# Two causal attentions with heads of 8: rebuilt in groups of four heads, with other layernorms

### Which function is being tuned?

```python
def layernorm(x):
    m = jnp.mean(x, axis=-1, keepdims=True)
    v = jnp.var(x, axis=-1, keepdims=True)
    return (x - m) / jnp.sqrt(v + 1e-05)

def attention_a(x):                      # "a": plain causal attention, H = 16, d = 8
    q, k, v = split(x @ in_proj_w.T + in_proj_b)
    scores = einsum('bqhd,bkhd->bhqk', q, k) * d ** (-0.5)
    scores = where(j > i, -inf, scores)
    return einsum('bhqk,bkhd->bqhd', softmax(scores), v) @ out_proj_w.T + out_proj_b

def attention_b(x):                      # "b": a second score of tanh'd queries and keys
    scores = einsum('bhid,bhjd->bhij', Q, K) / sqrt(8)
    QJ = einsum('bhid,hde->bhie', tanh(Q), J_attn)
    scores = scores + lambda_attn * einsum('bhie,bhje->bhij', QJ, tanh(K))
    scores = where(causal, -inf, scores)
    return einsum('bhij,bhjd->bhid', softmax(scores), V) @ Wo.T + bo

x = x + attention_a(layernorm(x))
x = x + butterfly_ffn(layernorm(x))
x = x + attention_b(layernorm(x))
x = x + butterfly_ffn(layernorm(x))
x = x + diagonal_attention(layernorm(x))
x = x + quantised_ffn(layernorm(x))
x = x + wide_attention(layernorm(x))     # 16 heads of 64
x = x + quantised_ffn(layernorm(x))
```

### What does the change do?

The parts in DRAM and the stacked rows are gone. Four heads form a group, each on 32 of the 128 partitions: its float32 queries and keys are projected with repeated, scaled weights, and GpSimd splits them into float16 parts in place (24 rows of parts and two rows for the shift in a; two operands in b). Score and maximum matmuls work on 32 rows each, two heads to a pair of PSUM banks, so that one VectorE reduce gives the maxima of two heads and one ScalarE exponential covers two heads. The work is cut into units (a group of heads, 512 queries), 16 for each attention, of 160 maximum steps and 160 score steps. A plan made ahead puts one of each, and one small piece of other work, into a slot. In a slot TensorE issues score pair, maximum pair, score pair, maximum pair, then in one block the four weighted sums of the step before, then the small piece. Score and maximum pairs share a ring of three pairs of banks; bank 6 takes the sums, bank 7 the small pieces. Division is done in SBUF behind each unit. A new phase at the start computes power-of-two scales. The layernorm is pipelined by 512 tokens, spreads its inverse root as two float16 parts, and calls the functions of ScalarE's next table ahead of need. Some loads are regrouped.

```diff
+                sp.dma_start(dst, src).then_inc(sig.sem, 16)
+                n_loads[sig] += 1
+
+            for name in ("a_in", "b_q", "b_k", "b_j", "cols"):
+                load(w[name][:, :], dram[name], early)
+            load(w["lam"][:, :], dram["lam"].partition_broadcast(P), early)
             sp.dma_start(w["XT"][:, :], dram["x_t"]).then_inc(fed.sem, 16)
-            for name in ("a_in", "a_out", "b_q", "b_k", "b_v", "b_o", "c_q", "c_k", "c_v", "c_o", "f_exp", "f_con",
-                         "d_qk", "d_v", "d_o", "cols"):
-                load(w[name][:, :], dram[name])
-            load(w["f_bexp"][0:1, :], dram["f_bexp"])
...
+ROOT_UNIT = 128.0
...
+def layernorm(k, w, src, dst, then=None):
...
                     for t in range(CH * c, CH * (c + 1)):
-                        mm = nc.tensor.matmul(ps[:, VARB, t:t + 1], sq[:, t * P:(t + 1) * P], w["mean"][:, 0:1],
+                        mm = nc.tensor.matmul(ps[:, VARB + c, t:t + 1], sq[:, t * P:(t + 1) * P], w["mean"][:, 0:1],
                                               start=True, stop=True)
-                mm.then_inc(var_in.sem, 1)
-
-                pe.wait_ge(inverted.sem, inverted.base + 1)
+                    mm.then_inc(var_in.sem, 1)
+
                 for c in range(CH):
+                    pe.wait_ge(inverted.sem, inverted.base + 3 * (c + 1))
                     for t in range(CH * c, CH * (c + 1)):
-                        mm = nc.tensor.matmul(ps[:, c, (t % CH) * P:(t % CH + 1) * P], rs[:, t:t + 1].broadcast_to([P, P]),
-                                              w["ident"][:, :], start=True, stop=True)
+                        at = slice((t % CH) * P, (t % CH + 1) * P)
+                        nc.tensor.matmul(ps[:, c, at], rh[:, t:t + 1].broadcast_to([P, P]), w["identh"][:, :],
+                                         start=True, stop=False)
+                        mm = nc.tensor.matmul(ps[:, c, at], rl[:, t:t + 1].broadcast_to([P, P]), w["identh"][:, :],
+                                              start=False, stop=True)
                     mm.then_inc(spread.sem, 1)
 
             @block.scalar
             def _(act):
+                nc.scalar.activation(spare[:, :], w["eps"][:, 0:1], ACT.Sqrt)
                 for c in range(CH):
                     act.wait_ge(centred.sem, centred.base + c + 1)
                     nc.scalar.activation(sq[:, chunk(c)], xc[:, chunk(c)], ACT.Square).then_inc(squared.sem, 1)
...
+                def finish(c):
+                    dve.wait_ge(spread.sem, spread.base + c + 1)
+                    nc.vector.scalar_tensor_tensor(dst[:, chunk(c)], xc[:, chunk(c)], 1.0 / ROOT_UNIT, ps[:, c, :],
+                                                   ALU.mult, ALU.mult)
+
                 for c in range(CH):
                     dve.wait_ge(mean_in.sem, mean_in.base + c + 1)
                     nc.vector.tensor_tensor(xc[:, chunk(c)], src[:, chunk(c)], ps[:, c, :],
                                             ALU.subtract).then_inc(centred.sem, 1)
-                dve.wait_ge(rooted.sem, rooted.base + 1)
-                nc.vector.reciprocal(rs[:, :], sd[:, :]).then_inc(inverted.sem, 1)
                 for c in range(CH):
-                    dve.wait_ge(spread.sem, spread.base + c + 1)
-                    nc.vector.tensor_tensor(dst[:, chunk(c)], xc[:, chunk(c)], ps[:, c, :], ALU.mult)
-    for s in (mean_in, centred, squared, spread):
+                    tiles = slice(c * CH, (c + 1) * CH)
+                    done = inverted.base + 3 * c
+                    dve.wait_ge(rooted.sem, rooted.base + c + 1)
+                    nc.vector.reciprocal(rs[:, tiles], sd[:, tiles]).then_inc(inverted.sem, 1)
+                    dve.wait_ge(inverted.sem, done + 1)
+                    nc.vector.tensor_scalar(rh[:, tiles], rs[:, tiles], ROOT_UNIT, None, ALU.mult).then_inc(inverted.sem, 1)
+                    dve.wait_ge(inverted.sem, done + 2)
+                    nc.vector.scalar_tensor_tensor(rl[:, tiles], rs[:, tiles], ROOT_UNIT, rh[:, tiles], ALU.mult,
+                                                   ALU.subtract).then_inc(inverted.sem, 1)
+                    if c >= 2:
+                        finish(c - 2)
+                finish(CH - 2)
+                finish(CH - 1)
...
-def narrow_attention(k, w, dram, kind, work=None):
...
+def narrow_scales(k, w):
...
+GROUPS = H // LANES
+SPREAD_UNIT = 1024.0
+
+
+def narrow_plan(kind):
+
+
+    units = [(j, c) for j in range(GROUPS) for c in (range(CH) if j % 2 == 0 else reversed(range(CH)))]
+    m_steps = [(u, i, kc) for u, (j, c) in enumerate(units) for i in range(CH) for kc in range(c + 1)]
+    s_steps = [(u, t) for u, (j, c) in enumerate(units) for t in range(CH * (c + 1))]
+    needs = {u: [("build", side, j, x) for side, upto in (("q", [c]), ("k", range(c + 1))) for x in upto]
+             for u, (j, c) in enumerate(units)}
...
+    while s_next < len(s_steps) or after["out"] < CH:
+        s = len(slots)
+        m_now, s_now, x_now = [], [], None
+        if m_next < len(m_steps):
+            u = m_steps[m_next][0]
+            if all(done(x_at, name, s - 2) for name in needs[u]):
+                m_now.append(m_next)
+                m_next += 1
+        for extra in range(2):
+            if s_next < len(s_steps) and (extra == 0 or s % EXTRA_EVERY == 0 and s_now and m_next < len(m_steps)):
+                u, t = s_steps[s_next]
+                if extra and t == 0:
+                    break
+                if done(x_at, ("turn", u), s - 2) and done(x_at, ("v", t // CH), s - 1):
+                    s_now.append(s_next)
+                    s_next += 1
...
+        slots.append((m_now, s_now, x_now))
...
+EXTRA_EVERY = 6
...
+def narrow_attention(k, w, kind, work=None):
...
+    RING, PRING, CTXB, XB = 3, 3, 6, 7
+    ring, xs = [], []
+    for m_now, s_now, x_now in slots:
+        first, rest = s_now[0:1], s_now[1:]
+        ring += [("s", 2 * n) for n in first] + [("m", 2 * m) for m in m_now]
+        ring += [("s", 2 * n + 1) for n in first] + [("m", 2 * m + 1) for m in m_now]
+        ring += [("s", 2 * n + p) for n in rest for p in range(2)]
+        if x_now is not None:
+            xs.append(x_now)
+    number = {entry: e for e, entry in enumerate(ring)}
+    x_number = {entry: e for e, entry in enumerate(xs)}
...
+                def entry(name):
+
+                    e = number[name]
+                    if e >= RING:
+                        who, n = ring[e - RING]
+                        out = exped if who == "s" else max_out
+                        pe.wait_ge(out.sem, out.base + n + 1)
+                    return pair(name)
+
+                def score(n, p):
+
+                    u, j, c, t, q0, m = s_piece(n)
+                    out, b = entry(("s", 2 * n + p)), j % 2
+                    if t == 0 and p == 0:
+                        pe.wait_ge(took_v.sem, took_v.base + taken_like(("turn", u)))
+                    keys, queries = slice(t * P, (t + 1) * P), slice(q0, q0 + m)
+                    masked = t >= CH * c
+                    operands = [(main["k"], main["q"])] if kind == "a" else [(pure["k"], pure["q"]), (main["k"], main["q"])]
+                    for x, (kt, qt) in enumerate(operands):
+                        for i, l in enumerate((2 * p, 2 * p + 1)):
+                            mm = nc.tensor.matmul(out[:, i, 0:m], kt[rows(l), b, keys], qt[rows(l), b, queries],
+                                                  start=(x == 0), stop=(not masked and x == len(operands) - 1),
+                                                  tile_position=(LANE * l, 0))
+                    if masked:
+                        for i in range(2):
+                            mm = nc.tensor.matmul(out[:, i, 0:P], w["identb"][:, :], w["mask_kq"][:, :], start=False,
+                                                  stop=True)
+                    mm.then_inc(scored.sem, 1)
+
+                def maxima(n, x):
+
+                    u, j, c, tile, kc, m = m_piece(n)
+                    out, b, p = entry(("m", 2 * n + x)), j % 2, 1 - x
...
+                    source = main if kind == "a" else pure
+                    masked = kc == c
+                    for i, l in enumerate((2 * p, 2 * p + 1)):
+                        mm = nc.tensor.matmul(out[:, i, 0:m], source["q"][rows(l), b, tile * P:(tile + 1) * P],
+                                              source["k"][rows(l), b, kc * BANK:kc * BANK + m], start=True,
+                                              stop=not masked, tile_position=(LANE * l, 0))
+                    if masked:
+                        for i in range(2):
+                            mm = nc.tensor.matmul(out[:, i, m - P:m], w["identb"][:, :], w["mask_qk"][:, :], start=False,
+                                                  stop=True)
+                    mm.then_inc(max_in.sem, 1)
+
+                def apply(n):
+
+                    u, j, c, t, q0, m = s_piece(n)
```

(153 more changed lines are left out.)

889 lines of the change are left out of this document (440 added, 449 removed).

### What did one profiled run look like?

How to read it: one execution, slowest core, us unless ns; L and a number is a source line. 1 busy time by engine, 2 the same in 40 slices (tenths; PEclk the granted TensorE clock), 3 DMA queues, 4 the chain that set the end, 5 groups by cost and what they waited for, 6 DMA issues and landing times. The chain is left out here.

```text
span 3801.7 us, 48410 instructions
## 1 busy us (share of the span) xinstructions
PE 3340.1 (88%) x18383; PEld 1218.2 (32%) x18383; DVE 2608.1 (69%) x3841; ACT 2023.1 (53%) x2756; POOL 1430.0 (38%) x1000
## 2 busy tenths in 40 slices
PE   3999999639999987688888786999999999999987
PEld 2333333313333334111111153333333333333334
DVE  3777777357777763799999934766666666666623
ACT  1455555214555542699999731555454554555533
POOL 0144432010111110000000001888888888888870
PEclk7899999769999997555555586999999999999998
DMA  3111110031001100212111000100000000000000
GB/s 110 48 46 40 53 34 11 24 97 31 26 17 39 30 14 22 52 14 18 15 17 16 4 1 14 28 15 15 15 14 15 18 25 15 15 15 14 15 1 11
DMA packets 72084, 97.08 MB, mean 26 GB/s; under 512 B 49325, under 2 KB 51373, under 8 KB 70830
## 3 DMA queue, kind: packets, MB, share of 16 engines
q1 hardware_dynamic: 61038, 80.31, 9.1%
q0 software_dynamic: 10816, 13.68, 1.4%
HBM read 53.94 MB, written 19.01 MB: 19 GB/s over the span
## 5 line engine op out<-in xcount | busy, mean ns | idle before, releaser
L1393 POOL TENSOR_TENSOR wi_acc<-wi_acc,wi_pr 128x1024 f32<-128x1024 f32 x448 | 1054.3, 2353 | 148.8 <-ACT wi_pr L1587 102.4
L601 DVE TENSOR_REDUCE na_pmax<-ps 128x1 f32<-128x512 f32 (+2 forms) x1360 | 761.1, 606 | 250.6 <-PE ps L514 163.4
L591 ACT ACTIVATE na_pr<-ps 128x1024 f32<-128x1024 f32 (+7 forms) x768 | 591.2, 775 | 595.4 <-PE ps L480 479.5
L1642 DVE TENSOR_REDUCE wi_pmax<-ps 128x1 f32<-128x512 f32 x1024 | 658.6, 686 | 353.4 <-PE ps L1465 352.5
L1587 ACT ACTIVATE wi_pr<-ps,d_undo 128x1024 f32<-128x1024 f32 x512 | 562.3, 1113 | 591.2 <-PE ps L1423 556.1
L962 PE MATMUL ps<-di_qs,di_ks 72*128 72x512 bf16 x1024 | 528.6, 620 | 85.9 <-ACT ps L990 28.2
L973 DVE TENSOR_REDUCE di_m_head<-ps 128x1 f32<-128x1024 f32 x512 | 580.6, 1211 | 15.1 <-PE ps L962 15.1
L990 ACT ACTIVATE ps<-ps,di_m_head 128x1024 f32<-128x1024 f32 x512 | 557.1, 1091 | 21.6 <-DVE di_m_head L973 21.5
L511 PE MATMUL ps<-na_ks,na_qs 96*128 96x512 bf16 (+3 forms) x1366 | 451.4, 365 | 104.2 <-DMA na_ks<-k_parts 103.0
L1437 PE MATMUL ps<-wi_pr,wi_v 128*64 128x512 f32 x2048 | 494.4, 603 | 1.2 <-ACT wi_pr L1587 1.2
L463 POOL DMA_DIRECT2D num_den<-na_us x256 | 138.8, 575 | 932.6 <-ACT na_us L582 930.6
(11 more groups left out here) (252 smaller groups left out, 3051.2 us busy)
## 6 DMA issues: line engine op xcount, KB each, us to landing
wi_qq<-wi_high SPq DMA_DIRECT2D x32, 256.0 KB, 4.3
na_qs<-q_parts SPq DMA_DIRECT2D x54, 96.0 KB
na_ks<-k_parts SPq DMA_DIRECT2D x54, 96.0 KB
q_parts<-na_qp SPq DMA_DIRECT2D x9, 512.0 KB
k_parts<-na_kp SPq DMA_DIRECT2D x9, 512.0 KB
bf_tu<-f_up POOLq DMA_DIRECT2D x9, 512.0 KB, 4.7
bf_td<-f_down POOLq DMA_DIRECT2D x9, 512.0 KB, 5.4
di_qs<-dq_parts SPq DMA_DIRECT2D x144, 32.0 KB
```

Of the source, the lines that this page charges most:

```text
L591: nc.scalar.activation(pr[:, n % RING, 0:m], src, ACT.Exp).then_inc(exped.sem, 1)
L601: nc.vector.tensor_reduce(pmax[:, j:j + 1], ps[:, MAXB[j % len(MAXB)], 0:m], AX.X, ALU.max).then_inc(max_out.sem, 1)
L1393: nc.gpsimd.tensor_tensor(part, so_far, pr[:, n % RING, :], ALU.add).then_inc(summed.sem, 2 if t == 1 else 1)
L1642: nc.vector.tensor_reduce(pmax[:, 2 * j + n:2 * j + n + 1], bank(e + n), AX.X, ALU.max).then_inc(took_v.sem, 1)
```

### How long did it take before?

| | us |
|---|---|
| time, median of three runs (3793.08 to 3801.1) | 3798.43 |
| the profiled execution's own time | 3803.41 |
| its span | 3801.7 |

### Faster or slower?

The edit hardly moved the run time (+0.24%).

The changed kernel takes 3807.25 us (median of seven runs, 3802.27 to 3810.14) against 3798.36 for the kernel before on the same chip, also of seven runs: a ratio of 1.0024, 95% interval 1.0013 to 1.0036. It is slower by a little, and the forecast 270 us are not there.

The account below looks back on a forecast made before the run. It took each attention slot's chain through three ring entries as the bound, with VectorE's and ScalarE's floors not reached. Attentions gain 250, layernorms and loads 30, new scales cost 10: 3798 - 270 = 3528 us, range 3390 to 3700.

Parts of the forecast that it names:

- The rebuilt attentions: Narrow attentions a and b: both together to take about 1,060 us, a gain of 250.
- one price: Both attention loops: about 2.85 us a slot, some 175 slots giving 500 us for a; b 530.
- 0.3 us for a small piece: In each attention slot: a small piece takes 0.3 us, counted within the 2.85 us.
- the right chain: Attention slot: second maxima wait for the first exponential, sums stand behind them in TensorE's order; about 2.85 us.
- Sums forecast at 0.75 us: Attention slot: the weighted sums take 0.75 us, or 0.64 for 1024 scores.
- the exponential, forecast at 0.9 on average: Attention slot: ScalarE's exponential takes 0.9 us on average, up to 1.03 us.
- VectorE's floor: Narrow attention: 320 reduces at up to 1.21 us, 336 us plus 30 for small pieces; not reached.
- ScalarE was forecast 320: Narrow attention: 320 exponentials at up to 1.03 us, about 290 us plus 30; not reached.
- The rival, the half clock: Attention loops: TensorE falls to half clock, slot 4.3 us, kernel about 4,020; strongest way to slower, slower in all 0.14.
- The rest: Outside the attentions: layernorms and loads gain 30 us, the new scales cost 10.

### Why was the prediction wrong?

The kernel was forecast 270 us faster, at 3528 us (3390 to 3700), with 84% for faster. It measured 3807.25, a ratio of 1.0024 [1.0013, 1.0036]: outside the range and on the other side.

The terms used here: the new plan has 186 slots in a and 190 in b. A bare slot holds one score step, one maximum step and no small piece, and does not follow a slot with two score steps. A second step is a second score step in one slot. A small piece is a projection, a turn, a division or an output that rides along in a slot.

**The main cause.** The rebuilt attentions were to take 1,060 us and took 1,404 (1,348 before), because the forecast gave every slot one price, 2.85 us in a and 3.03 in b, and slots with more than the bare work cost far more. The slots with a second step and the slots behind them were 194 us over the price; slots with a small piece beside scores and maxima 115 us; the start and the end of each attention 48 us. Slots with scores alone gave 11 back, and bare slots and slots with maxima alone came within 3 us in all. Of the two main parts the small pieces are the one that stays: without second steps the attentions still took 1,352 us, 292 over the forecast, and 205 of that were in the slots with a piece.

**The failed step: one price for every slot, with 0.3 us for a small piece and nothing for a second step.**

*The small pieces, mis-sized.* The sum put 0.3 us on every slot. With a piece in 89 of 186 slots of a that is about 0.6 us a piece, an estimate. Beside scores and maxima a piece made a slot of 4.42 us where a bare one took 2.90, and 4.74 against 3.14 in b: 1.5 to 1.6 us a piece. Most of it is not the clock: with full clock throughout it was 4.01 against 2.81, and 4.48 against 2.97. For a projection the timeline of ScalarE shows how:

```profile
290.45 0.69 ACT L797 ACTIVATE na_stage<-ps,na_nb_k 128x512 f32<-128x512 f32 x1 [1.53 <-PE ps L695]
291.04 2.11 ACT L776 ACTIVATE na_pr<-ps,n_undo 128x1024 f32<-128x1024 f32 x2
294.68 0.69 ACT L797 ACTIVATE na_stage<-ps,na_nb_q 128x512 f32<-128x512 f32 x1 [1.53 <-PE ps L695]
```

ScalarE waits 1.53 us for TensorE to finish the sums and then the projection behind them, drains it, and only then starts the next exponential. The piece's matmul and its 0.69 us of draining both lie in the loop: slots of this kind follow one another at 4.23 us here. With the sums and the piece both moved ahead of the second maxima in TensorE's order the kernel took 3846.04 us, against 3732.37 with the sums alone moved.

*The second steps, not priced at all.* The plan puts a second score step into 19 slots of a and 20 of b; the forecast only counted slots. Such a slot and the next take 10.4 us in a and 11.3 in b, against 5.8 and 6.3 for two bare ones of full width. Four exponentials run in a row, 4.13 us, and two blocks of sums behind them; half clock is in it too, about 197 of the 423 us of these slots. Without second steps, with each plan three slots longer, the kernel took 3747.54 us, 1.3% less than the kernel before. So they cost some 60 us of the 279 that the forecast missed by, and not 194: most of their overrun moved to other slots, where more pieces now stood beside scores and maxima (119 slots instead of 70) and the clock was no better (492 us at half instead of 536). With the sums moved ahead of the second maxima it took 3732.37, 1.8% less than the kernel before, and 53 us of that gain were in the slots behind a second step.

**The bare slot: the right chain, and some luck in the number.** Fill, exponential, second maxima, sums, next fill is the chain that the timeline shows. But the 2.85 us held 0.3 for a piece; a bare slot should have been 2.55 in a and averaged 2.90, or 2.81 at full clock. Sums forecast at 0.75 us took 0.99 at full width, and the exponential, forecast at 0.9 on average, 0.98. Too little for the chain and a piece's price on slots that have none cancelled each other. The Trainium skill, ScalarE: Activation LUTs, section What ACT_TABLE_LOAD costs, says that each one-column pointer operand of an activation adds about 93 ns. The full-width exponential now has such a scale, and went from 1025 to 1112 ns, 87 ns more, so the trace agrees.

**VectorE's floor: right.** Forecast 366 us for a, it was busy 366.3. ScalarE was forecast 320 and busy 331. Neither sets the pace of the whole attention, though VectorE is full, 4.9 to 5.0 of 5 us, where slots with maxima alone follow one another.

**The rival, the half clock: half true.** The forecast gave it as all or nothing, 4.3 us a slot throughout and 4,020 us. A full-width bare slot at half clock is indeed 4.38 us, but the clock alternates: it averages 0.79 of full in the loop of a and 0.85 in that of b, and is at half for 536 of the 1,404 us. The kernel before had 231 us at half, none of it in the loops. Slots that were brought back to full clock by filler matmuls became 19% shorter, and 27% where the sums were issued in two blocks of two heads instead of one block of four, second steps removed in both. On the 536 us that is 100 to 145 us, an estimate, and it overlaps the overruns above. It was not had by itself: with fillers the time at half clock fell to 284 us and the kernel still took 3825.34, as slots that had been at full clock took 57 us more.

**The rest: better than forecast.** The layernorms went from 223.4 to 165.4 us, the start before the first stage from 21.0 to 12.8, and the quantised parts from 81.7 to 76.0; the new scales cost 11.7, near the 10 forecast. All that is not attention became 56 us shorter, where 20 was forecast. The forecast also took the two attentions of the kernel before for 1,310 us, and by their first and last instructions they took 1,348. These two errors, 36 and 38 us, offset 74 of the 344; had the rest given only its 20, the kernel would have been some 1% slower than the one before.

**What stays open.** No run took the small pieces out, so their price rests on slots of the same run with and without one, and on the timeline for projections; the 19 other pieces beside scores and maxima in a, at 4.69 us a slot on average, were not taken apart. How much of the second steps' overrun is half clock was not separated either, nor was the start of each attention taken apart. That the sums sit in one of two loops through the ring of three bank pairs wherever the block stands is read from two timelines; no run took the sums away or had a longer ring.

### What carries over to other kernels?

When a change replaces one full engine by a planned interleave of three engines, price each kind of slot in the plan, and above all the irregular ones, by the in-order queue of every engine that touches them; here 148 of 349 slots were 309 us over one common price. A term that is spread over all slots, as the small piece was, makes the regular slot look right when it is not. The old loop, with TensorE busy 480 of 500 us, kept full clock, and the new one, busy 497 of 610, averaged 0.79: a design that opens waits in TensorE has to earn that loss back as well. Before a plan takes a step out of turn, count the slots that it saves: 39 second steps saved six.

### What did the runs show of the hardware?

- Two float32 matmuls of 512 columns in two 32-wide column strips held TensorE as long as four in four strips did, 0.99 us at full clock, from the first of them to the next matmul (170.04 to 171.03 us with the sums in halves, 537.61 to 538.60 in the changed kernel). Matmuls of different strips are best issued all together.
- Two score matmuls in two row strips with the two maximum matmuls of the other row strips start within 0.01 us of each other (535.69 and 535.70) and last 0.39 us each: four row strips ran at once.
- The granted clock fell to half 24 times in attention a of the changed kernel, where TensorE is busy 497 of 610 us and the clock averages 0.79. It averaged 0.96 and 0.97 in the kernel with halved sums and no second steps, where TensorE was busy 551 of 580 and 617 of 640 us.
